# A selective-scan and attention kernel: two of three gate products move behind the second drive of each recurrence step

### What does this kernel compute?

```python
xr, gate = jnp.split(x @ W_in.T, 2, axis=-1)
...                      # convolution, silu, layer norm of xr: xn
Bm, Cm, dt = jnp.split(xn @ W_xproj.T, 3, axis=-1)
dt = jnp.tanh(dt @ W_dt.T + b_dt) * 0.01
A = -jnp.tanh(A_log)
Ad = 1.0 + dt * A
Bd = Bm * jnp.minimum(jnp.linalg.norm(xn, axis=-1, keepdims=True), 1.0)

def step(h, inputs):
    ad, bd, xt, ct = inputs
    h = jnp.clip(h * ad[:, :, None] + bd[:, :, None] * xt[:, None, :], -10.0, 10.0)
    yt = jnp.einsum('bd,bdh->bh', ct, h)
    return (h, yt)
_, ys = jax.lax.scan(step, h0, ...)
y = ys.transpose(1, 0, 2) + D * xn
return y * jax.nn.silu(gate) @ W_out.T
```

### What was edited?

The first of the three gate products of a step stays between the two drives; the other two are issued behind the second drive, ahead of the read. The number of instructions, their operands and their waits stay as they are.

```diff
                 for t in range(TB):
                     drive(t, 0)
-                    for part in range(3):
-                        gate_part(3 * (TB * (i % 4) + t) + part)
+                    gate_part(3 * (TB * (i % 4) + t))
                     drive(t, 1)
+                    gate_part(3 * (TB * (i % 4) + t) + 1)
+                    gate_part(3 * (TB * (i % 4) + t) + 2)
                     if t > 0:
                         read(n, par, t - 1)
                     elif not (first and i == 0):
```

### Where does the old version spend its time?

How to read it: one execution, slowest core, us unless ns; L and a number is a source line. 1 busy time by engine, 2 the same in 40 slices (tenths; PEclk the granted TensorE clock), 3 DMA queues, 4 the chain that set the end, 5 groups by cost and what they waited for, 6 DMA issues and landing times. The chain is left out here.

```text
span 3776.0 us, 63999 instructions
## 1 busy us (share of the span) xinstructions
PE 3529.8 (93%) x21992; PEld 2200.9 (58%) x21992; DVE 2867.4 (76%) x3425; ACT 1431.4 (38%) x3671; POOL 1621.8 (43%) x1323
## 2 busy tenths in 40 slices
PE   8999994599999999999997999979999999999997
PEld 6676673333333333333334788867777777777776
DVE  7989886699999999999997655545556565555654
ACT  4887875111111111111111111235555555555554
POOL 1888887365656666666663300012221222212221
PEclk9999996699999999999999999989999999999999
DMA  3555445678788778888786667633233222232321
GB/s 116 174 182 187 167 171 206 127 184 191 188 195 189 191 186 189 186 200 190 186 189 234 228 241 255 237 109 98 87 92 97 94 97 86 87 102 87 103 65 55
DMA packets 296252, 589.85 MB, mean 156 GB/s; under 512 B 62256, under 2 KB 112032, under 8 KB 278176
## 3 DMA queue, kind: packets, MB, share of 16 engines
q1 hardware_dynamic: 242784, 484.95, 46.5%
q10 hardware_dynamic: 48192, 86.01, 7.5%
q0 software_dynamic: 5120, 16.78, 1.1%
HBM read 399.88 MB, written 187.70 MB: 156 GB/s over the span
## 5 line engine op out<-in xcount | busy, mean ns | idle before, releaser
L930 DVE CUSTOM_DVE_ANT_0 sc_state<-sc_state,sc_bx_ps,sc_kc 128x1024 f32<-128x1024 f32 x1016 | 1285.3, 1337 | 8.5 <-PE sc_bx_ps L859 7.3
L887 PE MATMUL sc_y_ps<-sc_state,sc_c_cols 128*32 128x512 f32 x4088 | 545.7, 606 | 1.7 <-POOL sc_c_cols L829 1.7
L859 PEld LDWEIGHTS sc_bx_ps<-sc_x_rows,sc_b_rows 48*128 48x128 bf16 x2048 | 98.1, 92 | 649.1 <-DVE sc_state L930 385.8
L859 PE MATMUL sc_bx_ps<-sc_x_rows,sc_b_rows 48*128 48x512 bf16 x2048 | 400.4, 388 | 34.7 <-POOL sc_b_rows L821 31.6
L962 ACT ACTIVATE sc_gate<-sc_gate_ps 128x512 f32<-128x512 f32 x128 | 76.5, 598 | 933.2 <-issue 837.4
L1562 ACT ACTIVATE at_probs<-at_scores,at_less 128x128 f32<-128x128 f32 x1024 | 362.1, 402 | 83.2 <-DVE at_less L1673 83.2
L326 DVE SCALAR_TENSOR_TENSOR fr_conv<-fr_xr_ps,conv_w,fr_conv 128x508 f32<-128x508 f32 (+2 forms) x384 | 283.6, 742 | 58.7 <-ACT fr_conv L383 49.1
L1306 POOL TENSOR_TENSOR scales<-scales,at_x 128x512 f32<-128x512 f32 x64 | 81.2, 1269 | 501.1 <-DVE scales L1693 501.1
L821 POOL TENSOR_TENSOR sc_b_rows<-sc_b_rows,sc_mask 112x1024 bf16<-112x1024 bf16 x128 | 271.0, 2139 | 56.4 <-DMA sc_b_rows<-bparts 56.4
L1297 POOL TENSOR_TENSOR at_norm<-at_var,powers 128x1 f32<-128x1 f32 x64 | 42.1, 657 | 551.7 <-DVE at_var L1645 551.4
L1562 ACT ACTIVATION_READ_ACCUMULATOR at_probs<-at_scores,at_less 128x1 f32 x1024 | 247.8, 242 | 0.0
(11 more groups left out here) (272 smaller groups left out, 7513.4 us busy)
## 6 DMA issues: line engine op xcount, KB each, us to landing
sc_x_rows<-xparts SPq DMA_DIRECT2D x384, 256.0 KB, 7.4
xparts<-fr_parts SPq DMA_DIRECT2D x384, 128.0 KB, 1.7
xn<-fr_xn SPq DMA_DIRECT2D x64, 512.0 KB, 2.7
sc_dx<-xn SPq DMA_DIRECT2D x256, 128.0 KB, 9.4
gate<-sc_gate ACTq DMA_DIRECT2D x128, 256.0 KB, 6.0
y<-sc_y ACTq DMA_DIRECT2D x256, 128.0 KB, 3.8
me_y<-y SPq DMA_DIRECT2D x32, 1024.0 KB, 9.2
me_gate<-gate SPq DMA_DIRECT2D x64, 512.0 KB, 7.1
```

The source lines that it names most:

```text
L859: mm = pe.matmul(bx_ps[g][:, dh * 512:(dh + 1) * 512], b_rows[rows, par, g, t], x_rows[rows, par, g, t * 512:(t + 1) * 512], start=True, s ...
L887: mm = pe.matmul(y_ps[t // 4][rows, :], c_cols[:, at_par, g, t], state[:, t % 2, g, dh * 512:(dh + 1) * 512], start=t % 4 == 0, stop=t % 4 ...
L930: op = nc.vector._custom_dve(bass.dve_ops.TENSOR_ADD_SAT, out=state[:, t % 2, g], in0=over(zero[:], [P, DI]) if n % NTB == 0 and t == 0 el ...
```

### How long did it take before?

| | before |
|---|---|
| median of three runs | 3775.46 us (3772.89 to 3780.38) |
| the profiled execution | 3777.59 us, span 3776.0 us |
| TensorE busy in the span | 3529.8 us (93%) |
| VectorE busy in the span | 2867.4 us (76%) |
| recurrence on VectorE (line 930) | first instruction at 715.9 us, last ends at 2020.8 us |
| one VectorE instruction of line 930 | 1337 ns mean, 1327 shortest, 1346 longest |
| from 1300 to 1500 us | TensorE busy 200.00, VectorE 200.00 of 200 us, granted clock 1.00 |

### Faster or slower?

Change in run time: +2.6%.

| | before | after |
|---|---|---|
| median | 3775.72 us (6 runs) | 3876.65 us (6 runs, 3871.43 to 3876.97) |
| ratio | | 1.0261, 95% interval 1.0248 to 1.0275 |
| the profiled execution's span | 3776.0 us | 3875.2 us |
| recurrence on VectorE, first start to last end | 715.9 to 2020.8: 1304.9 us | 720.0 to 2121.3: 1401.3 us |

What follows compares the result with a forecast made beforehand. TensorE's order was taken to bound the recurrence at 2.54 us a step; gate products in two runs cost 1.00 us for 0.90, so 0.10 us times 512 steps, about 51 us more: 3826 us, between 3775 and 3865.

Steps and rivals of the forecast that it cites:

- the price of the lone product: On TensorE, the one gate product left between the two drives of a step was to cost about 0.33 us.
- the ends of a run: On TensorE, the ends of a run of gate products pay about 0.1 us more, for the switch between matmul kinds.
- That TensorE sets the pace: In the recurrence, TensorE's order bounds a step at 2.54 us; VectorE alone would need about 2.51 us.
- The pair behind the second drive: On TensorE, the two gate products after the second drive were to cost 0.34 + 0.33 = 0.67 us.
- The prediction's way to a faster kernel: Gate-to-read switch hides its weight load, TensorE's step falls under VectorE's 2.51 us: about 3764 us; chance of faster 0.12.
- The wait of the second drive: Second drive, about 0.65 us after the first, might wait shortly for the state update it needs; nothing put on it.

### Why was the prediction wrong?

**The cause.** The step on TensorE grew from 2.54 to 2.73 us because the three gate products of a step, which had been one run between the two drives, became two runs (one product between the drives, two behind the second), and TensorE was the engine that set the pace. A run costs 0.23 us for each product and 0.20 us for its two ends: 0.43 us for one product, 0.67 for two, 0.90 for three, all as measured. One more run in each of 512 steps is 512 x 0.20 = 102 us; the kernel became 100.9 us slower. With the run cut at another place (two products before the second drive, one behind) it took 3873.34 us, 95 us more than before; cut into three, it took 3976.28 us, 198 us more. The price goes by the number of runs, not by where the second drive stands.

**The step that failed: the price of the lone product.** The prediction said that the ends of a run each pay about 0.1 us, and then priced the lone product at 0.33 us, as the last of a run. A lone product is first and last at once and pays at both ends: 0.43 us. The forecast of 0.10 us a step and 51 us was thus half of what came, and the range ended at 3865 us, 12 us short of the 3876.65 measured.

**What held.** That TensorE sets the pace: in the kernel before, a drive started 0.65 us after the state update that it needed had ended, and in the changed one VectorE's idle time before its updates rose from 8.5 to 73.6 us while TensorE stayed full. The pair behind the second drive took 0.34 + 0.33 us, as forecast, and the read 1.00, as before. The prediction's way to a faster kernel, in which the change from gate to read hides its weight load (for about 3764 us, or 3765 by its own terms), did not come: the product ahead of the read took 0.33 us, as ahead of a drive.

**The wait of the second drive, for which the prediction put nothing.** It hardly occurred. The second drive came 0.74 us after the first (0.65 was forecast), and the update that it needs had ended 0.39 us after the first; in four of 511 steps alone was the drive held up. But the wait would be the price of moving the drive alone. With all three products behind the second drive, the run stays whole and TensorE stands still instead: the drive starts 0.05 us after the update's end, two steps take 5.40 us, and the kernel took 3863.46 us, 85 us more than before. The two costs did not add up in the changed kernel: with the lone product between the drives the second one comes later, the update ends earlier against the longer step, and the drive no longer meets the wait.

**What lies in the 0.20 us.** In these steps a drive splits the array by rows (two matmuls of 48 rows side by side, which start 0.003 us apart), a gate product uses all of it, and a read splits it by columns. With drives that use 112 rows of the whole array (which compute another drive than the kernel needs), the data types still changing between drive and gate product, the two drive matmuls and the lone product between them took 0.67 us, 0.22 each, so the cost at the change between drive and gate product was gone. The page "TensorEngine Tiling (Array Packing)" of the Trainium skill, section Key Properties, says that changing the tiling mode drains TensorE; these numbers agree with it. They don't show how the 0.20 us is divided between a drain and a weight load that can't be hidden: within a run the next weight load begins 0.23 us ahead of its matmul, at the start of a run only with it, and the experiment changed both together: there the lone product's weight load began 0.23 us after the drive, with the drive's second matmul still running, where it had begun 0.32 us after it. It also put the two matmuls of a drive one behind the other, so it bears on the cause of the price, not on whether whole-array drives are worth having.

### What carries over to other kernels?

When TensorE is the full engine and takes its work in order, count the changes between kinds of matmul in a step as well as the matmuls, and take the price of a run from the starts of runs of two lengths; a run of one pays at both ends. Here the changes in a step went from four to five with two runs and to six with three: each additional change cost 0.20 us, and not the 0.1 us of one end, because a drive took its 0.32 us whether a read or a gate product came behind it. Independent filler work belongs in one run, at a place where the matmul behind it would otherwise wait. Before moving a matmul forward, look how long ago its wait was over: if it was not waiting, there is nothing to win, and if it comes early enough it will begin to wait.

### What did the runs show of the hardware?

The price of a run was nearly the same in all neighbourhoods: a lone gate product took 0.42 to 0.43 us between two drives, between drive and read, and between read and drive. A busy TensorE (200.00 of 200 us) looked the same with 0.20 us a step lost at such changes as without; only the distances between starts show it.
